# Attention values multiplied one step later, with a third probabilities buffer

## What was changed

The values of step g are multiplied in step g + 1, between its two groups of events, and those of the last step behind everything. Probabilities rotate through three buffers; the third is y[1], so the residual rows of chunk 1 are loaded only when the last values are done. The copy of the accumulator, its store and the load of the next values move one step later too.

```diff
--- before.py
+++ after.py
@@ -454,7 +454,7 @@
     for c in range(4):
         add(AT["y", PASS["f1", c], 2, CT - 1] + 1, "x1", c)
     for c in range(2):
-        add(AT["norm", PASS["q", c + 2], CT - 1] + 1, "res", c)
+        add(AT["norm", PASS["q", 2], CT - 1] + 1 if c == 0 else AT["step", STEPS - 1] + 2, "res", c)
         add(AT["y", PASS["f2", c], 2, CT - 1] + 2, "res", c + 2)
     for c in range(4):
         for t in range(CT):
@@ -480,7 +480,7 @@
         for half in range(2):
             add(AT["event", TURN[q][half]] + 1, "max", q, half)
     for b in range(B):
-        add(AT["step", (b + 1) * BQ * NS - 1] + 2, "sums", b)
+        add(AT["step", (b + 1) * BQ * NS - 1] + 4, "sums", b)
         add(AT["invert", (b, PIECES - 1)] + 1, "inverse", b)
         for c in (2 * b, 2 * b + 1):
             for piece in range(2):
@@ -563,6 +563,7 @@
                 ks.append(xl[0][:, :, :].rearrange("p (a b) t -> p a (b t)", a=2))
                 vq = [sb(f"vq{i}", [P, QT, 4, ONES], F32, heads) for i in range(2)]
                 pr = [sb(f"probs{i}", [P, 4, HALF], F32, heads) for i in range(2)]
+                pr.append(y[1][:, :, :])
                 osb = [sb(f"osb{i}", [P, HALF], F32, heads) for i in range(2)]
         banks = ctx.enter_context(nc.psum_tensor("fb", [P, BANKS, CHUNK], F32))
         fb = [banks[:, i, :] for i in range(BANKS)]
@@ -801,7 +802,9 @@
                             if c < 2:
                                 sp.wait_ge(norm_ok, NUMBER["norm", PASS["q", c + 2], CT - 1] + 1)
                                 sp.wait_ge(y_out[c % 2], y_stores("f1", c + 2))
-                            else:
+                            if c == 1:
+                                sp.wait_ge(pv_ok, STEPS)
+                            if c >= 2:
                                 sp.wait_ge(y_out[c % 2], y_stores("f2", c - 2))
                             sp.dma_start(y[c % 2][:, :, :], rows(x1_far, c)).then_inc(y_in[c % 2], 16)
                         elif what == "out":
@@ -1010,9 +1013,9 @@
                         pool.wait_ge(ones_ok, 2 * RINGQ)
                     if kind == "step":
                         q, j = what // NS, what % NS
-                        if j == HQ:
+                        if j == HQ + 1:
                             store_o(q, 0)
-                        if j == 0 and q > 0:
+                        if j == 1 and q > 0:
                             store_o(q - 1, 1)
                             if q + 1 < QUADS:
                                 load_v(q + 1)
@@ -1330,7 +1333,10 @@
                 def exps(g, pair):
                     _, half, j, q0, width = step(g)
                     act.wait_ge(st_ok, 2 * g + pair + 1)
-                    nc.scalar.activation(pr[g % 2][:, 2 * pair:2 * pair + 2, 0:width], pst[pair][:, :, 0:width],
+                    if g == 2 and pair == 0:
+                        act.wait_ge(y_out[1], y_stores("f1", 3))
+                        act.wait_ge(norm_ok, NUMBER["norm", PASS["q", 3], CT - 1] + 1)
+                    nc.scalar.activation(pr[g % 3][:, 2 * pair:2 * pair + 2, 0:width], pst[pair][:, :, 0:width],
                                          ACT.Exp, scale=SCALE).then_inc(ex_ok, 1)
 
                 def output(q, half):
@@ -1364,8 +1370,10 @@
                     if kind == "step" and what + 1 < STEPS:
                         exps(what + 1, 1)
                     flush(2 if kind == "first" else 1)
-                    if kind == "step" and what % NS in (HQ - 1, NS - 1):
-                        output(what // NS, 0 if what % NS == HQ - 1 else 1)
+                    if kind == "step" and what > 0 and what % NS in (0, HQ):
+                        output((what - 1) // NS, 0 if what % NS == HQ else 1)
+                    if kind == "step" and what == STEPS - 1:
+                        output(QUADS - 1, 1)
 
             @block.tensor
             def _(pe):
@@ -1581,7 +1589,7 @@
                         pe.wait_ge(v_in[q % 2], 16 * (q // 2 + 1))
                     for h in range(4):
                         last = nc.tensor.matmul(po[32 * h:32 * h + ONES, q0 - half * HALF:HALF],
-                                                vq[q % 2][:, j, h, :], pr[g % 2][:, h, 0:width],
+                                                vq[q % 2][:, j, h, :], pr[g % 3][:, h, 0:width],
                                                 start=j == 0, stop=j == HQ * (half + 1) - 1,
                                                 tile_position=(0, 32 * h))
                     last.then_inc(pv_ok, 1)
@@ -1606,9 +1614,12 @@
                                 scores(what + 1, pair)
                         for u in OF_STEP[what][0]:
                             event(u)
-                        values(what)
+                        if what > 0:
+                            values(what - 1)
                         for u in OF_STEP[what][1]:
                             event(u)
+                        if what == STEPS - 1:
+                            values(what)
                     for i in items:
                         if ITEMS[i][0] in PE_KINDS:
                             unit(ITEMS[i])
```

## The computation

```
x = x + 0.5 * ffn(layernorm(x))
x = x + attention(layernorm(x))      # 32 heads of 16, rotary positions, causal
x = x + 0.5 * ffn(layernorm(x))

scores = einsum('bqhd,bkhd->bhqk', xq, xk) * hd ** -0.5
probs = softmax(where(causal, scores, -1e30))
out = einsum('bhqk,bkhd->bqhd', probs, xv) @ wo.T
```

## The kernel as it stood

| | |
|---|---|
| median of three | 1506.37 us (1502.67 to 1506.95) |
| the profiled execution's own time | 1510.37 us |
| its span | 1508.6 us |
| TensorE busy | 1431.5 us (95%) |
| VectorE busy | 814.6 us (54%) |
| ScalarE busy | 510.1 us (34%) |
| GpSimd busy | 415.7 us (28%) |
| probabilities' exponentials | 384, 156.3 + 155.6 us |
| value products | 1,536, 168.5 us |

### Profiler output for the unedited kernel

How to read it: one execution, slowest core, us unless ns; L and a number is a source line. 1 busy time by engine, 2 the same in 40 slices (tenths; PEclk the granted TensorE clock), 3 DMA queues, 4 the chain that set the end, 5 groups by cost and what they waited for, 6 DMA issues and landing times.

```text
span 1508.6 us, 23289 instructions
## 1 busy us (share of the span) xinstructions
PE 1431.5 (95%) x9220; PEld 1005.4 (67%) x9220; DVE 814.6 (54%) x1424; ACT 510.1 (34%) x769; POOL 415.7 (28%) x490
## 2 busy tenths in 40 slices
PE   4799999999999999899999999999999999899999
PEld 3677778778787767454454454444587888688887
DVE  6664444542433385688888898886154232434222
ACT  4442220121111110566666666665521111111111
POOL 3431112753212242633232222330311121111111
PEclk9999999999999999899999999997999999999999
DMA  8247876787566575634334354322046566454753
GB/s 283 112 167 279 310 280 232 262 298 253 181 206 240 187 262 188 196 94 97 69 87 99 79 134 102 83 63 72 25 168 226 199 260 241 165 223 167 256 192 138
DMA packets 78107, 270.66 MB, mean 179 GB/s; under 512 B 14576, under 2 KB 26544, under 8 KB 56496
## 3 DMA queue, kind: packets, MB, share of 16 engines
q1 hardware_dynamic: 58800, 226.95, 43.3%
q0 software_dynamic: 9984, 25.44, 6.7%
q10 hardware_dynamic: 9216, 16.78, 3.3%
HBM read 204.11 MB, written 64.49 MB: 178 GB/s over the span
## 4 chain that ended last, share of the span: by engine, by line
PE 82%; ACT 5%; DVE 4%; issue 3%; DMA 3%; POOL 2%; ACTq 1%; SPq 1%; DVEq 0%; POOLq 0%
PE fb L1387 53%; PE po L1583 9%; PE psc L1542 6%; ACT probs L1333 3%; PE fb L1567 3%; PE pst L1567 3%; PE fb L1542 2%; DMA slot<-slots_scratch 2%; PE fb L1508 1%; PE fb L1432 1%; ACTq L1310 1%; PE psc L1508 1%; DVE max_half L1176 1%; POOL gs L956 1%; PE pst L1508 1%
## 5 line engine op out<-in xcount | busy, mean ns | idle before, releaser
L1387 PE MATMUL fb<-xh,slot 128*128 128x512 f32 (+1 forms) x1664 | 533.3, 395 | 10.6 <-DMA slot<-slots_scratch 3.6
L1387 PEld LDWEIGHTS fb<-xh,slot 128*128 128x128 f32 (+1 forms) x1664 | 310.6, 187 | 84.7 <-issue 5.1
L1387 PE MATMUL fb<-xl,slot 128*128 128x512 f32 (+1 forms) x832 | 325.5, 391 | 0.0
L945 POOL TENSOR_TENSOR gs<-gb,gs 128x512 fp32r<-128x512 f32 (+1 forms) x88 | 113.6, 1291 | 540.7 <-ACT gs L1290 540.6
L1387 PE MATMUL fb<-slot,gs 128*128 128x512 f32 (+1 forms) x1020 | 242.4, 394 | 2.1 <-DMA slot<-slots_scratch 2.0
L1387 PEld LDWEIGHTS fb<-slot,gs 128*128 128x128 f32 (+1 forms) x1020 | 190.1, 189 | 47.1 <-issue 7.0
L1176 DVE TENSOR_REDUCE max_half<-psc 128x1 f32<-128x512 f32 (+3 forms) x313 | 197.9, 656 | 39.1 <-PE psc L1542 18.0
L1333 ACT ACTIVATE probs<-pst 128x1024 f32<-128x1024 f32 x192 | 156.3, 814 | 162.2 <-PE pst L1508 117.3
L1265 ACT ACTIVATE th<-fb 128x512 f32<-128x512 f32 (+1 forms) x88 | 52.5, 596 | 452.1 <-PE fb L1387 447.0
L1387 PEld LDWEIGHTS fb<-xl,slot 128*128 128x128 f32 (+1 forms) x832 | 155.5, 187 | 33.1
L1095 DVE SCALAR_TENSOR_TENSOR ub<-th,fb 128x512 f32<-128x512 f32 (+1 forms) x88 | 60.5, 687 | 213.0 <-ACT th L1265 213.0
(11 more groups left out here) (109 smaller groups left out, 1694.9 us busy)
## 6 DMA issues: line engine op xcount, KB each, us to landing
slot<-slots_scratch SPq DMA_DIRECT2D x141, 1024.0 KB, 5.0
slots_scratch<-slot SPq DMA_DIRECT2D x17, 1024.0 KB, 3.9
slots_scratch<-stage SPq DMA_DIRECT2D x8, 1024.0 KB, 6.7
o_scratch<-osb POOLq DMA_DIRECT2D x32, 256.0 KB, 3.8
ks<-kh_scratch SPq DMA_DIRECT2D x44, 128.0 KB, 5.4
qs<-qh_scratch POOLq DMA_DIRECT2D x88, 64.0 KB, 2.5
v_scratch<-va SPq DMA_DIRECT2D x16, 272.0 KB, 2.5
vq<-v_scratch POOLq DMA_DIRECT2D x16, 272.0 KB, 7.4
```

The costliest lines, as they stand in the source:

```text
L945: nc.gpsimd.tensor_tensor(g[0:n, 1, :], gb[k % 2][0:n, :], g[0:n, 0, :].bitcast(F32), ALU.subtract).then_inc(gl_ok, 1)
L1387: last = nc.tensor.matmul(bank, w, x, start=i == 0, stop=i == len(pairs) - 1)
```

## On the chip

Slower: a run takes 1.6% more time than it did.

The changed kernel takes 1529.63 us, median of four executions (1526.17 to 1538.79); the kernel before took 1506.66 us beside it. The ratio is 1.016, with a 95% interval of 1.0106 to 1.0214. The profiled execution is the slowest of the four, 1538.79 us, so the profile shows the loss somewhat larger than the median does.

What follows compares the result with a forecast made beforehand. TensorE was taken to bound the attention steps. Half-starts win 6 to 7 us, VectorE takes back 2 to 3, so 1506.4 less about 4 gives 1502.5 us, range 1496 to 1511.

Steps and rivals of the forecast that it cites:

- The step that failed: In the attention steps: TensorE bounds, its multiplications are only moved, so at most about 15 us of idle can be won.
- a third buffer takes no wait away: In attention: values already find their probabilities ready, 2.2 us of waiting for ScalarE in 1,536 loads, so it removes none.
- The late load of the residual rows: After the last values: the second chunk's residual rows load behind the first chunk's output products and should hide.
- The 11 us put down for the products that hide it: After attention: first chunk's output products, some 11 us, estimated from 0.39 us each, 12 to a tile, four tiles.
- waiting for the exponentials shrinks: At 32 half-starts: 256-column values replace 128-column ones, 0.2 us more work under the second scores' wait, winning 6 to 7 us.
- the share given back to VectorE: In steps with most score events: VectorE's maxima set those now holding the 128-column values; 2 to 3 us taken back.
- The other side: Wide event step with short values bound by VectorE and ScalarE: 32 half-starts lose 0.3 us each, about +9 us, 1515 us; slower 0.16.

## Looking back

### Why the prediction missed

The forecast was 1502.5 us, with a range of 1496 to 1511; the kernel took 1529.63 us. It was meant to be slightly faster and is 1.6% slower.

**The main cause.** Attention runs over 16 quads of four heads, 12 steps each; a step's value products multiply its probabilities with the values. Multiplying them one step later moves the narrow value products of a quad's end, 256 and 128 columns, beside the narrowing scores of the next quad's start. There TensorE has so little to do that its clock falls at times to 1.2 GHz: before each of two falls in mid-attention it spent 0.41 us of 3.4 us on value products, where the stretch ahead has 1.45, and then it ran at half clock for 17.1 us, which cost 5.6 us. Over attention the mean granted clock went from 0.96 (470.2 us) to 0.90 (495.0 us), 41 and 102 us at half clock. At the 5.6 us lost per 17.1 us the difference is an estimate of 20 us, and 0.23 us per quad at full clock makes 3.7 us more; together 24 us, where 24.8 were measured. Of the 61 us more at half clock, 34 are the two falls in mid-attention. The other 27 lengthen falls that the kernel before has too, at attention's start and end; what made these longer was not taken apart.

Few value products alone don't bring the clock down. The kernel before has a stretch with 0.41 us of them too, recorded busy for 3.00 us of 3.4, with scores of 512 and 384 columns beside them instead of 384 and 256, and it keeps the full clock. So does the changed kernel at most of its quad starts: 11 of 13 in the profiled execution.

**That the clock is the cause, and not waits,** is shown by adding work. One more product of 128 rows and 256 columns at the start of quads 1 to 14 kept the clock at 1.00 from 650 to 1010 us, and the kernel took 1530.87 us, no slower than without it (1529.63) by more than its executions vary, though each quad took 0.76 us longer at full clock. The same product in a step that was full already left mean clocks of 0.91 and 0.92 in the profile, and 1540.12 us. Each kernel was profiled once, and their executions overlap in time (1528.88 to 1538.37 and 1527.63 to 1544.56 us). The changed kernel's own executions vary with the clock: 1526.17 us at a mean of 0.969, 1538.79 us at 0.959. And TensorE idles less after the change: it was busy for 87.73 us of 90 before, 88.83 after (650 to 740 us).

**The step that failed** was the first: that the multiplications are only moved, so that TensorE's load in attention can be counted in busy time and waits at a constant clock. The profile before held the warning: its mean clock was 0.96 up to 1055 us and 0.86 behind it, the latter where events, the products and reductions that find row maxima, had run out; I read the busy time there and passed over the clock. So the sum had no term for it, while about 20 of the 24.8 us lie in that term.

The Trainium skill, in "TensorE: Matmul & The Clock Gate", Part 1, says: "the default state is throttled, and activity releases the throttle". The traces agree so far: fine stretches stand at 1.00 or 0.50, each fall shown here follows one with few value products, and the clock came back behind 17.1 us in which TensorE was busy without a gap. The same page of the Trainium skill tells, in "A second HAM failure mode: psum-queue depth-cycling", of a kernel that pauses for moments between groups of products so often that its clock swings. Here short pauses don't decide it: the fall came with TensorE recorded busy for 3.15 of 3.40 us, and the kernel before kept the full clock through a stretch with 3.00.

**Right: a third buffer takes no wait away.** With the buffer alone and the values in their own step the kernel took 1507.25 us against 1504.54, ratio 1.0008 (0.9985 to 1.003). The late load of the residual rows hides, as forecast. The 11 us put down for the products that hide it don't follow from their terms (0.39 us times 12 times 4 is 18.7); in the trace they take 16.4 us, and the load lands in 5.9.

**Right in size: waiting for the exponentials shrinks.** The second scores waited 11.0 us in 32 times before and 4.8 us in 18 after, 6.2 us less where 6 to 7 were forecast. It brought no time. **Not as forecast: the share given back to VectorE.** It was put at 2 to 3 us, from the 18.2 us in 44 times that weight loads waited for VectorE's maxima; that wait became 16.0 us in 44 times. Another of the kind grew, at the products that turn the running maxima, from 10.8 to 16.1 us in 15 times; how much of that fell in time at half clock was not looked at. In sum more was lost than won even at full clock: a steady quad takes 28.86 us there, against 28.63. Which overlap between products was lost was not isolated; it is 3.7 us of the 24.8.

**The other side** was named as 9 us, by a step bound by VectorE and ScalarE. The direction was the one that came, but the mechanism wasn't, and the price was too low: TensorE doesn't wait more in the steady quads, where it idles 1.2 us of 90 after the change and 2.3 before.

### What to carry to other kernels

When TensorE's work is re-ordered, the mean load isn't enough: lay the order out in time, look for the thinnest few microseconds, and compare them with the thinnest of before. Look at the rows and columns of all products there, not at the busy share and not at one kind of product. Narrow products of one stage shouldn't be moved beside narrow products of the next. A granted clock below 1.00 in a stretch of the profile before says that the kernel loses its clock in places already, and then the clock belongs in the sum and in the range.

### What the runs showed of the hardware

- The clock fell with TensorE recorded busy for 3.15 of 3.40 us, and in the kernel before it stayed full through a stretch with 3.00. Records of small products overlap and hide how little the array does.
- Once down, it stayed down for 17.1 us, through full steps of 512-column values at half speed, a group of eight records in 1.91 us instead of 1.05. In kernels with other orders of the values it came back after 3.4 to 13.7 us in most quads.
- Half clock for 17.1 us cost 5.6 us and not 8.5: part of the time here doesn't stretch with the clock. Waiting is at most a little of it, since TensorE idles 1.2 us of 90 at full clock; the rest was not isolated.
- One added product a quad, 0.70 us in the records and its result not used, was free in sum in the thin place (1530.87 against 1529.63 us). In a full place the kernel took 1540.12 us, though a quad at full clock got only 0.47 us longer there and 0.76 us in the thin place.
- Single executions of one kernel differ in part through the clock: the changed kernel took 1526.17 us at a mean clock of 0.969 and 1538.79 us at 0.959. Not wholly: with the third buffer alone, executions at a mean clock of 0.985 took 1499.7 to 1508.28 us.
